# Graph layer and routed experts in 16 groups: opening and closing written out, biases folded on TensorE, logits from split operands

### What does this kernel compute?

```python
x = x + relu(sum over three directions of (adj == r) @ ((h + b_r) * sigmoid(h @ Wg.T + bg_r)))   # h = layernorm(x) @ W.T
x = x + ffn(layernorm(x))
# ffn: 6 experts of three 128x128 layers, the best 2 of each token
rh = relu(f @ router_w1 + router_b1)
expert_logits = softmax(rh @ router_w2 + router_b2)
top_w, top_i = top_k(expert_logits, 2); routing_weights = softmax(top_w)
h1 = relu(f @ w1[e] + b1[e]); h2 = relu(h1 @ w2[e] + b2[e]); out_e = h2 @ w3[e] + b3[e]
combined = sum over the chosen experts of routing_weights * out_e
```

### What was edited?

The pipeline of the first run is written out call by call for the opening and for the last groups, on each engine in an order of its own; the middle groups are written out too, as calls of `iteration` with constants, so that the first run has no hardware loop. The stagger of the calls differs. `loop_edges` gets two buffers.

Biases: one row of each is loaded in place of a copy to all partitions, and the weights are centred and given their bias by two matmuls each (`centred`), from which ScalarE and VectorE split them; the normalised input gets 1 added when it leaves PSUM. Loads have semaphores of their own. The logits take a split operand: partitions 0 to 63 hold the negated low part and 64 to 127 the high part of the router's hidden layer, against the split weights in 12 columns; VectorE adds the two halves. The flag is made in the last groups, every engine reads it before its pipeline ends, and the last group has its own addition and store behind the branch.

```diff
-def pipeline(eng, iteration, behind, ahead, run):
+def pipeline(eng, iteration, behind, ahead):
...
+        router_h = sb("router_h", [P, TOK], F32R)
...
-        logit_w = sb("logit_w", [P, EXPERTS])
+        raw_logit = sb("raw_logit", [P, EXPERTS])
+        logit_w = sb("logit_w", [P, 2 * EXPERTS], F32R)
...
+        def centred(ps_, w, bias):
+
+            nc.tensor.matmul(ps_, centre[:, :], w, start=True, stop=False)
+            return nc.tensor.matmul(ps_, part_row[:, :], bias, start=False, stop=True)
...
+            def norm1_high(g):
...
+                    nc.scalar.activation(xg_hi[:, :], ps_a, ACT.Identity, bias=1.0).then_inc(s_xg_hi, 1)
...
+            def router_relu_all(g):
...
+                    nc.scalar.activation(router_all[ROUTER_H:P], ps_b[ROUTER_H:P], ACT.Relu).then_inc(s_router_all, 1)
...
+            def router_low(g):
...
+                    nc.gpsimd.tensor_tensor(router_h[:, :], router_all[:, :], router_h[:, :].bitcast(F32),
+                                            ALU.subtract).then_inc(s_router_lo, 1)
...
                 if name == "z":
                     dve.wait_ge(s_logits, c + 1)
-                    done = v.tensor_tensor(R["z"], pr_logits, logit_bias[:, :].unsqueeze(1).to_broadcast(wide), ALU.add)
+                    done = v.tensor_tensor(R["biased"], pr_logits[:, :, 0:EXPERTS],
+                                           logit_bias[:, :].unsqueeze(1).to_broadcast(wide), ALU.add)
+                elif name == "sum_z":
+                    after("z")
+                    done = v.tensor_tensor(R["z"], pr_logits[:, :, EXPERTS:2 * EXPERTS], R["biased"], ALU.add)
...
+            G = FIRST_RUN
+            if run == 0:
...
+                pe_turn_loop(pe)
...
+                for i in range(3, 11):
+                    iteration(i, i, i % 2)
...
+                sum_flags()
+                third_layer(G[14], 4)
...
+                third_layer(G[15], 3)
+                read_flag(pe)
+                third_layer(G[15], 4)
+                third_layer(G[15], 5)
+                transpose_output(G[15], ("residual2", G[14]))
+            else:
+                pipeline(pe, iteration, 2, 2)
...
         def if_general(eng, general, again):
 
-            eng.wait_ge(s_flag, 1)
-            found = eng.value_load(flag[0:1, 0:1], min_val=0, max_val=1)
-            with eng.If_ne(eng.to_reg(found), 0):
+            with eng.If_ne(found[eng], 0):
                 general(eng)
                 again(eng, 1)
...
             def _(sp):
                 sp_pipeline(sp, 0)
                 if_general(sp, general_sp, sp_pipeline)
+                store_last(sp)
```

More of the change, by code:

```diff
@@ L52, in live, with last_of, __init__, frame @@
     return not isinstance(g, int) or 0 <= g < GROUPS
-def pipeline(eng, iteration, behind, ahead, run):
+def last_of(g):
+    return isinstance(g, int) and g == GROUPS - 1
+class Group:
+    def __init__(self, k, c, buf):
+        self.k, self.c, self.buf = k, c, buf
+def frame(i, n, parity):
+    return lambda d: Group(i + d, n + d, (parity + d) % 2)
+FIRST_RUN = [Group(k, k, k % 2) for k in range(GROUPS)]
+def pipeline(eng, iteration, behind, ahead):
     first = (behind + 1) // 2
@@ L302, in tok3 @@
             return ap.rearrange("p (b d) -> p b d", b=GB)
[L304 to L320, removed]
+        N_LOGIT, N_BIAS = 3, 4
@@ L338, in sp_pipeline @@
             gnn = run == 0
-            def iteration(i, n, parity):
[L341 to L402, removed]
-                spread_weights(-1, 0)
-                spread_weights(-1, 1)
-                spread_weights(-1, 2)
-                load(4)
-                set_up(-3, load_rest)
@@ new lines, in load_adj, with store_weights @@
+            def load_adj(g):
+                if gnn and live(g.k):
+                    wait(sp, s_edges, g.k - 1)
+                    wait(sp, s_over, g.k - 1)
+                    sp.dma_start(tok3(adj_in[:, g.buf]), adj_v[:, bass.ds(g.k, 1)].rearrange("p g b d -> p (g b) d"))\
+                        .then_inc(s_adj_loaded[g.buf], DMA)
+            def store_weights(g):
+                if live(g.k):
+                    c, buf = g.c, g.buf
+                    turned, spread = count(sp, c + 1), count(sp, DMA * (c - 1))
+                    sp.wait_ge(s_ident, 1)
+                    wait(sp, s_w_rows, spread)
+                    wait(sp, s_wb[0], spread)
+                    wait(sp, s_wb[1], spread)
+                    wait(sp, s_wb[2], spread)
+                    sp.wait_ge(s_w_turned, turned)
+                    for q in range(P // BLK):
+                        sp.dma_start(w_mem[buf, :, :, q * BLK:(q + 1) * BLK].rearrange("k l t -> l k t"),
+                                     w_turned[q * BLK:q * BLK + LANES, :, :]).then_inc(s_w_stored, DMA)
@@ new lines, in spread_weights @@
+            def spread_weights(g, pair):
+                if live(g.k):
+                    c, buf = g.c, g.buf
+                    read, spread = count(sp, c - 1), count(sp, DMA * c)
+                    stored = count(sp, 4 * DMA * (c + 1))
+                    sp.wait_ge(s_ident, 1)
+                    sp.wait_ge(s_w_stored, stored)
+                    if pair == 0:
+                        wait(sp, s_l3[0], read)
+                        wait(sp, s_w_rows, spread)
+                        sp.dma_start(w_rows[0:BIAS_ROWS, buf, :],
+                                     w_mem[buf, 1:4].rearrange("k (e b) t -> (k e) (b t)", b=GB))\
+                            .then_inc(s_w_rows, DMA)
+                    sp.wait_ge(s_ident, 1)
+                    wait(sp, s_v2[2 * pair], read)
+                    wait(sp, s_v2[2 * pair + 1], read)
+                    wait(sp, s_wb[pair], spread)
+                    rows = w_mem[buf, 0, 2 * GB * pair:2 * GB * (pair + 1)].rearrange("l t -> (l t)")
+                    sp.dma_start(wb[:, buf, 2 * pair:2 * pair + 2, :].rearrange("p e t -> p (e t)"),
+                                 rows.partition_broadcast(P)).then_inc(s_wb[pair], DMA)
@@ new lines, in iteration @@
+            def iteration(i, n, parity):
+                at = frame(i, n, parity)
+                store(at(-2))
+                store_weights(at(0))
+                spread_weights(at(0), 0)
+                spread_weights(at(0), 1)
+                spread_weights(at(0), 2)
+            G = FIRST_RUN
+            if run == 0:
+                load_x(G[0])
+                load_adj(G[0])
+                load_x(G[1])
+                load_layer(sp, 0)
+                load_adj(G[1])
+                load_layer(sp, 1)
+                load_x(G[2])
+                load_logits(sp)
+                load_biases(sp)
+                load_layer(sp, 2)
+                load_adj(G[2])
+                load_x(G[3])
+                load_adj(G[3])
+                load_x(G[4])
+                load_adj(G[4])
+                load_x(G[5])
+                load_adj(G[5])
+                store_weights(G[0])
+                spread_weights(G[0], 0)
+                spread_weights(G[0], 2)
+                spread_weights(G[0], 1)
+                load_x(G[6])
+                load_adj(G[6])
+                store_weights(G[1])
+                spread_weights(G[1], 1)
+                spread_weights(G[1], 2)
+                spread_weights(G[1], 0)
+                store_weights(G[2])
+                spread_weights(G[2], 0)
+                spread_weights(G[2], 1)
+                spread_weights(G[2], 2)
+                store(G[0])
+                load_x(G[7])
+                load_adj(G[7])
+                store_weights(G[3])
+                spread_weights(G[3], 0)
+                spread_weights(G[3], 1)
+                spread_weights(G[3], 2)
+                store(G[1])
+                load_x(G[8])
+                load_adj(G[8])
+                store_weights(G[4])
+                spread_weights(G[4], 0)
+                spread_weights(G[4], 1)
+                spread_weights(G[4], 2)
+                store(G[2])
+                load_x(G[9])
+                load_adj(G[9])
+                store_weights(G[5])
+                spread_weights(G[5], 0)
+                spread_weights(G[5], 1)
+                spread_weights(G[5], 2)
+                store(G[3])
+                load_x(G[10])
+                load_adj(G[10])
+                store_weights(G[6])
+                spread_weights(G[6], 0)
+                spread_weights(G[6], 1)
+                spread_weights(G[6], 2)
+                store(G[4])
+                load_x(G[11])
+                load_adj(G[11])
+                store_weights(G[7])
+                spread_weights(G[7], 0)
+                spread_weights(G[7], 1)
+                spread_weights(G[7], 2)
+                store(G[5])
+                load_x(G[12])
+                load_adj(G[12])
+                store_weights(G[8])
+                spread_weights(G[8], 0)
+                spread_weights(G[8], 1)
+                spread_weights(G[8], 2)
+                store(G[6])
```

(297 more changed lines are left out.)

1847 lines of the change are left out of this document (1301 added, 546 removed).

### Where does the old version spend its time?

One profiled execution on the slowest core, in us unless ns is written; L12 is line 12 of the kernel. 1 busy time (PEld: TensorE's weight loads), 2 busy tenths in 40 slices (PEclk: granted clock), 3 DMA queues, 4 the chain that ended last, 5 costly groups with the idle time before them and its releaser, 6 DMA issues.

```text
span 347.4 us, 7060 instructions
## 1 busy us (share of the span) xinstructions
PE 307.3 (88%) x1594; PEld 252.0 (73%) x1594; DVE 277.8 (80%) x972; ACT 219.2 (63%) x468; POOL 199.8 (58%) x234
## 2 busy tenths in 40 slices
PE   0743759799999999999999999999999999999980
PEld 0431637488888888888888888888888888888750
DVE  1672573999898998999999999999999797979540
ACT  1434435577777777768676767687776866665530
POOL 5234320676676757575767675757667674554580
PEclk9985858999999999999999999999999999999996
DMA  6901025216171717161626253534432323334411
GB/s 178 231 12 50 6 64 185 61 49 204 45 242 43 242 36 247 36 242 38 218 62 200 79 191 91 182 100 146 135 124 86 109 97 96 127 93 161 190 30 41
DMA packets 44320, 41.41 MB, mean 119 GB/s; under 512 B 10322, under 2 KB 37732, under 8 KB 44292
## 3 DMA queue, kind: packets, MB, share of 16 engines
q1 hardware_dynamic: 42212, 39.94, 36.2%
q10 hardware_dynamic: 2080, 1.18, 1.2%
HBM read 36.13 MB, written 4.98 MB: 118 GB/s over the span
## 4 chain that ended last, share of the span: by engine, by line
PE 70%; DMA 3%; DVE 3%; issue 2%; ACT 1%; SPq 1%; POOL 1%; DVEq 0%; ACTq 0%
PE ps_l L1022 16%; PE ps_l L1025 16%; PE ps_l L1023 16%; PE ps_side L1029 5%; PE ps_side L1073 4%; PE ps_route L1105 3%; DMA wb<-w_mem 2%; PE ps_side L1063 2%; PE ps_side L1061 2%; PE ps_side L1062 2%; DVE v L927 1%; PE ps_l L1142 1%; PE ps_side L1023 1%; PE ps_side L1025 1%; PE ps_side L1022 1%
## 5 line engine op out<-in xcount | busy, mean ns | idle before, releaser
L494 POOL TENSOR_TENSOR r_lo<-v,r_hi 128x512 fp32r<-128x512 f32 x96 | 124.0, 1292 | 76.8 <-ACT r_hi L610 76.6
L602 ACT ACTIVATE r_hi<-ps_l 128x512 fp32r<-128x512 f32 x96 | 56.9, 593 | 40.3 <-PE ps_l L1025 38.9
L1022 PE MATMUL ps_l<-r_hi,w_hi 128*128 128x512 f32 x192 | 79.7, 415 | 1.3 <-DVE v L927 1.2
L927 DVE SCALAR_TENSOR_TENSOR v<-ps_l,minus_bias,wb 128x512 f32<-128x512 f32 x96 | 71.2, 742 | 8.0 <-PE ps_l L1025 2.4
L1025 PE MATMUL ps_l<-r_lo,w_hi 128*128 128x512 f32 x192 | 76.2, 397 | 0.9 <-POOL r_lo L494 0.9
L1023 PE MATMUL ps_l<-r_hi,w_lo 128*128 128x512 f32 x192 | 76.0, 396 | 0.0
L610 ACT ACTIVATE r_hi<-v 128x512 fp32r<-128x512 f32 x96 | 60.0, 625 | 15.6 <-DVE v L927 15.5
L917 DVE SCALAR_TENSOR_TENSOR r_lo<-ps_l,r_hi 128x512 fp32r<-128x512 f32 x96 | 64.3, 681 | 5.3 <-ACT r_hi L602 5.3
L536 ACT ACTIVATE xn<-X,shift,rstd 128x128 f32 (+1 forms) x128 | 52.5, 486 | 3.7 <-POOL shift L469 3.7
L487 POOL TENSOR_SCALAR loop_edges<-adj_in 128x512 f32<-128x512 int32 x16 | 24.1, 1508 | 39.2 <-PE ps_side L1073 39.2
L1025 PEld LDWEIGHTS ps_l<-r_lo,w_hi 128*128 128x128 f32 x192 | 36.1, 188 | 10.4 <-POOL r_lo L494 1.7
(11 more groups left out here) (122 smaller groups left out, 511.3 us busy)
## 6 DMA issues: line engine op xcount, KB each, us to landing
wb<-w_mem SPq DMA_DIRECT2D x48, 512.0 KB, 4.8
X<-in_x_dram SPq DMA_DIRECT2D x16, 256.0 KB, 2.8
adj_in<-in_adj_dram SPq DMA_DIRECT2D x16, 256.0 KB, 3.2
out_dram<-X SPq DMA_DIRECT2D x16, 256.0 KB, 2.3
w_mem<-w_turned SPq DMA_DIRECT2D x64, 12.0 KB
raw_all<-in_L_ffn_expert_w_dram SPq DMA_DIRECT2D x2, 384.0 KB
w_rows<-w_mem SPq DMA_DIRECT2D x16, 36.0 KB
raw_all<-in_L_ffn_expert_w_dram ACTq DMA_DIRECT2D x1, 384.0 KB, 8.0
```

Source lines behind the costliest of these rows:

```text
L494: nc.gpsimd.tensor_tensor(r2_lo[:, r], v2[:, e % 2], r2_hi[:, r].bitcast(F32), ALU.subtract)\
L602: nc.scalar.activation(r1_hi[:, e], ps_l1[e % 2][:, :], ACT.Relu).then_inc(s_r1_hi[e], 1)
L927: v.scalar_tensor_tensor(v2[:, e % 2], ps_l2[e % 2][:, :], minus_bias2[:, e:e + 1], wb[:, buf, e], ALU.max, ALU.mult).then_inc(s_v2[e], 1)
L1022: t.matmul(ps_, w_hi_, x_hi, start=start, stop=False)
```

### How long did it take before?

| | us |
|---|---|
| time, median of 3 runs | 350.31 (350.04 to 350.46) |
| the profiled execution | 349.08 |
| its span in the profile | 347.4 |
| PE busy | 307.3 (88%) |
| DVE busy | 277.8 (80%) |
| ACT busy | 219.2 (63%) |
| POOL busy | 199.8 (58%) |

### What was expected?

The prediction took TensorE to bound the middle, with further time lost at both ends: 350.3 - 6.2 (logits) - 12 (opening) - 2.5 (end) = 329.6 us, with a range of 320 to 341 us.

### What happened to the run time?

Change in run time: -7.3%.

The changed kernel takes 324.98 us (median of four, 322.77 to 327.08) against 350.38 us (350.04 to 350.66): the ratio is 0.9275, with a 95% interval of 0.9196 to 0.9354. The profiled execution took 323.26 us, with a span of 321.5 us against 347.4 us, so the profiles have 25.9 us to explain.

What follows compares the result with a forecast made beforehand.

Steps and rivals of the forecast that it cites:

- All three sources that it named: Whole kernel: logits 6.2 us less, opening 12 us less, end 2.5 us less.
- The logits: Middle groups, TensorE: four single passes at 0.4 us replace fp32 passes at 0.79 us; 6.2 us less over 16 groups.
- the opening: Between 20 and 50 us: some 20 us lost on TensorE, of which the change was counted to win 12 us.
- The closing: End of the kernel: with the flag read before the last products, 2.5 us less.
- the four means named for the opening: Opening: small bias rows for broadcasts, weights centred on TensorE, split waits, setup off VectorE; 12 us together.
- The estimate from four transposes: Logits: four transposes, which also load four 128x128 blocks, take 0.44 us, so four single passes take about 0.4 us.
- The way to a slower kernel: Middle groups: longer logit path and extra addition make VectorE the bound, 19.1 us a group, 352.6 us; slower had chance 0.07.
- The additions per group that the forecast named: Middle groups: VectorE one small addition, GpSimd a 128x512 subtraction, ScalarE a half-height relu; all stay below 17.7 us.
- The statement that TensorE has no idle time from about 60 us on: From about 60 to 330 us TensorE never idles, 18.05 us per group of four graphs; only work taken off it counts.

### Why the prediction held, and where its sizes were off

It forecast 329.6 us, within 320 to 341 us; the measured time is 324.98 us. All three sources that it named exist: 20.7 us in all against 25.4 us measured, and 25.9 us between the profiles. The logits and the opening were taken too small, and the closing was about right. The 12 us for the opening were judged and not added up from rows, so it is in part luck that they come this near.

- The main cause is the opening, estimated at 12 us of some 20 us that it was seen to lose. As the remainder between the profiles 13.5 us fall to it. With fp32 logits and the flag read behind the last store put back into the changed kernel, 16.3 us against the kernel before were left, of which 1.8 us lie in the middle groups. The forecast counted the low clock into the loss (9.5 us of full-clock work in 30 us), but the means that it named were aimed at loads, waits and VectorE, and none at the clock. That step was incomplete: the waits also brought the clock down. With waits of the old opening filled by 90 matmuls that nothing reads, the granted clock between 20 and 50 us went from 0.62 to 0.72 up to 1.00, and the kernel before took 345.4 us in place of 349.7 us. The Trainium skill says on the page "TensorE: Matmul & The Clock Gate", in the section "What's actually happening", that the engine's clock is gated by how busy it has been; the trace agrees, with the clock at 0.69 in the ten microseconds that hold the old kernel's wait of 5.3 us, and the four transposes behind that wait at 1.12 us, against 0.66 us with the wait filled.
- The small loads and split waits, two of the four means named for the opening without a size, are worth 2.9 us by the traces. With wide bias rows and one wait for four loads put back, TensorE starts 2.9 us later, and the changed kernel took 331.6 us, 6.6 us more. Its first logits are 6.0 us late, but 3.1 us of that also show in the run with nothing but fp32 logits put back, whose loads are the small ones: there too TensorE stayed at its lower level for longer. The 2.9 us and the 4.4 us of the clock were measured on different kernels and are not added up. The rest of the opening's gain, the new order of its calls above all, was not measured by itself, so its cause is argued and not shown.
- The logits, estimated at 0.4 us and 6.2 us in all, take 0.36 us against 0.81 us by the spacing: 7.2 us over 16 groups. With fp32 operands alone put back a group rose from 17.49 to 17.93 us. The estimate from four transposes, which also load four stationary blocks (0.44 us), was near enough.
- Another 0.11 us a group, 1.8 us in all, were not forecast. They are still there with fp32 logits, and writing out the loop alone left a group at 18.06 us. Most of it is a spacing of 0.2317 us in place of 0.2334 us between products; why was not isolated.
- The closing, estimated at 2.5 us, was worth 2.4 us from the last addition to the end (7.0 to 4.6 us) in a pair of runs that differed by it and the written-out loop (341.5 against 344.7 us; 0.96 us of that lay in the opening), and 3.4 us between the kernel before and the changed one (7.7 to 4.3 us). Putting the late read back into the changed kernel together with fp32 logits did not show it in the times, 333.5 us against 334.6 us with fp32 logits alone. The traces of these two have ends of 7.7 and 5.9 us, so no more than 1.8 us was to be seen there, and single executions of these kernels differ by 3 to 4 us.
- The way to a slower kernel, VectorE as the bound at 19.1 us a group, did not come about: it is busy 16.71 us of a group's 17.49 us, GpSimd 13.23 us and ScalarE 14.20 us. The additions per group that the forecast named are in these numbers, and TensorE has no idle time in the group. The 19.1 us were not worked out from rows. The statement that TensorE has no idle time from about 60 us on was a little too wide: between 60 and 80 us of the kernel before it is busy 17.63 us of 20 us, and VectorE 19.27 us.

### What carries over to other kernels?

Where one engine is saturated in the middle, take work off that engine, and look for the rest at the two ends. In an opening count a wait of TensorE twice, for its length and for the slow matmuls behind it: here filling such waits with useless matmuls gave 4.4 us. Real setup work put there would do its own work as well, but no run here shows that by itself. A flag that nearly always says the same should be read, and its branch taken, before the last store and not behind it: the end was 2.4 us shorter for it in one pair of runs.

### What did the hardware show that was not expected?

The granted clock in the rows does not tell everything at the start. In the changed kernel it is 1.00 from 10 to 20 us, yet the first gate products, of 256 columns each, stand 0.21 us apart, which is the level of 1.2 GHz (1.2 columns in a nanosecond); at 23.9 us they stand 0.12 us apart, near the level of 2.4 GHz:

```profile
14.88 0.41 PE L2018 MATMUL ps_side<-hg_hi,xg_lo 128*128 128x256 f32 x1
15.10 0.41 PE L2016 MATMUL ps_side<-hg_hi,xg_hi 128*128 128x256 f32 x1
15.31 0.41 PE L2017 MATMUL ps_side<-hg_lo,xg_hi 128*128 128x256 f32 x1
...
23.87 0.28 PE L2018 MATMUL ps_side<-hg_hi,xg_lo 128*128 128x256 f32 x1
23.98 0.28 PE L2016 MATMUL ps_side<-hg_hi,xg_hi 128*128 128x256 f32 x1
```

The spacing of equal matmuls is the better witness of the level.

Nor does the level rise at the same time in every execution. With the same calls and loads up to there, the four transposes at about 21 us took 0.63 us and the first logits started at 33.24 us in the trace of the changed kernel; in the two runs with fp32 logits the transposes took 1.11 us and the logits started at 36.35 and 36.37 us. A difference of 3 us between two single runs can be this alone.

An fp32 matmul of the logits has two records and costs 0.20 us with its load (0.81 us for four), one in the split type 0.09 us (0.36 us for four): a factor of 2.2. The Trainium skill counts four passes for true fp32 (the page "FP8 and Floating Point Precision", in the section "TensorE Precision Notes"); with 6 to 12 moving columns the runs here show the smaller factor, so the gain of a change of type is to be read from the spacing and not from a count of passes.
